# A transformer layer on one core: first chunk projected alone, the tail reordered, products of a zero tile in TensorE's gaps

## The chip, the core and the metric

The kernel runs on one core of one Trainium2 chip. The core has five engines that each follow a program of their own and meet at semaphores: TensorE (PE, matrix products; its weight loads are listed as PEld), VectorE (DVE), ScalarE (ACT), GpSimd (POOL) and SyncE (SP), whose queue issues the transfers. The metric is the device time of one execution in microseconds; the lower the better.

## The reference

One layer over 2048 tokens of width 128: linear attention with a second-order feature map, then a mixture of 12 experts in two steps, each followed by a residual and a layer norm. In short:

```python
def taylor_exp(x):                       # 16 -> 1 + 16 + 256 features
    x2 = (x[..., :, None] * x[..., None, :]).reshape(*x.shape[:-1], d * d) / r2
    return jnp.concatenate([ones, x / rrd, x2 / rd], axis=-1)
...
qf, kf = taylor_exp(q), taylor_exp(k)    # 16 heads of 16; values 64 wide
A = jnp.tril(jnp.einsum('bhnf,bhmf->bhnm', qf, kf))
y = jnp.einsum('bhnm,bhme->bhne', A, v)
z = 1.0 / (jnp.einsum('bhlf,bhlf->bhl', qf, jnp.cumsum(kf, axis=2)) + EPS)
x = _layernorm(x + (y * z[..., None]).transpose(0, 2, 1, 3).reshape(b, l, -1) @ Wo)
...
C1, C2, C3 = (route_combine_weights(x @ P_w.T, U, 3, TAU) for U in (U1, U2, U3))   # top 3 of 12, softmax
h = gelu(mixture(x, C1, W1))             # sum over e of C[:, e] * (x @ W[e].T)
x = _layernorm(x + mixture(h, C2, W2) + C3 @ b2)
```

## The kernel before

The tokens are worked in 16 chunks of 128. Chunk k goes through attention against a running state, the output projection, a norm, a transposition (x1) and the experts; the experts of chunk c = k - 1 run inside the loop step of chunk k, next to the scores of chunk n = k + 1. Each engine's program is written out by hand, so the order of calls in the source is the order on the engine. The engines wait on semaphores, of which each call raises one.

On TensorE a loop step (chunk(k), line 447) is: turn_x1(c), attend(k,0) with route(c) in its middle, query_features(n), attend(k,1), first(c,2) and first(c,0), turn_y, query_rest(n), first(c,1), grow_state, scores(n), project_y(k), turn(c), keys(n), a projection, grow_delta(k), values(n,0), bias2(c), values(n,1), and the three of second(c,u). first and second are the products with the expert weights, each in three parts of reduced precision (in_parts: high by high, high by low, low by high), so that w1, w2, x1 and the hidden layer are needed split into a high and a low part.

Ahead of the loop stand the projections of query and key. project_unit(U) (line 228) makes one of four units of a group of four chunks, 512 columns in one go; units 0 to 3 are made first, with VectorE and ScalarE copying them to SBUF (take_query_unit, take_unit), units 4 and on inside the loop. Then come query_features(0), query_rest(0), scores(0), keys(0), the two of values(0,u), and a small product for the routing weights. PSUM has eight banks: two, s01 (bank 0 and 1), for the state, four, named A, B, C and DB (together abcd), for nearly everything else, and two, EB and FB (ef), for attention. keys(0) goes to A and values(0) to C and B, banks which the masks of scores(0) must have read first. Unit 5 goes to A at the end of chunk 0.

w1 and w2 share one buffer, w_raw, with the weights of keys and values; w1 is loaded when those have been split, w2 when w1 has. ScalarE rounds w1 to its high part (line 629) and VectorE subtracts (line 886), GpSimd does both for w2 (lines 1113 and 1115) at the end of its step of chunk 0. x1T_all keeps the transposed x1 of all chunks.

After the loop the tail, with f = 14 and g = 15, finishes the last two chunks: on TensorE from line 512, on ScalarE from 751, on VectorE from 1002, on GpSimd from 1146. Three outputs are finished there: second_sum (line 928) adds up the scaled expert products, output_stats takes mean and variance on VectorE, output_deviation the inverse deviation on GpSimd, output scales on ScalarE.

Of the kernel before, what the change touches and what calls it, by code (L numbers as in the profile page):

```python
# [15 lines left out]
P = 128  # L16
# [62 lines left out]
def block_kernel(nc, x, xT, wqk, wkv, wo, p_w, uT, w1T, w2T, b2, consts, sents, out):  # L79
    with ExitStack() as ctx:  # L80
# [16 lines left out]
        w_raw = sb("w_raw", [D, NE * D])  # L97
# [19 lines left out]
        x1T_all = sb("x1T_all", [D, T])  # L117
# [28 lines left out]
        rs = sb("rs", [P, 1])  # L146

# [33 lines left out]
        pool_step, table_ready = sem("pool_step"), sem("table_ready")  # L181
        N_INIT_G = 5
# [18 lines left out]
        with nc.Block() as block_:  # L201
            @block_.sync
            def _(sp):

                sp.dma_start(wqk_sb[:], wqk).then_inc(in_qk, 16)
                sp.dma_start(xT_all[:, 0:GRP], xT[:, 0:GRP]).then_inc(in_qk, 16)
                sp.dma_start(cst[:], consts).then_inc(in_cst, 16)
                sp.dma_start(wkv_sb, wkv).then_inc(in_kv, 16)
                sp.dma_start(xT_all[:, GRP:T], xT[:, GRP:T]).then_inc(in_xT, 16)
                sp.dma_start(wo_sb[:], wo.rearrange("(t p) d -> p t d", p=P)).then_inc(in_wo, 16)  # L210
                sp.dma_start(x_all[:], x.rearrange("(c p) d -> p c d", p=P)).then_inc(in_x, 16)
# [6 lines left out]
                sp.wait_ge(w1_lo_ready, NU)  # L218
                sp.dma_start(w_raw[:], w2T).then_inc(in_w2, 16)
# [6 lines left out]
            def _(pe):  # L226

                def project_unit(U, dst):

                    G, u = U // 4, U % 4  # L230
                    if U == 0:
                        pe.wait_ge(in_qk, 32)
                    if U == 4:
                        pe.wait_ge(in_xT, 16)
                    nc.tensor.matmul(dst[:], wqk_sb[:, u], xT_all[:, G * GRP:(G + 1) * GRP],  # L235
                                     start=True, stop=True).then_inc(unit_done, 1)

                def wait_qk(n):

                    G = n // CPG  # L240
                    pe.wait_ge(qk_ready_v, 2)
                    pe.wait_ge(qk_ready, 2 + 4 * G)

                def query_features(n):

                    if n % CPG == 0:
                        wait_qk(n)
# [8 lines left out]
                    if n == 1:  # L256
                        pe.wait_ge(rw_ready, 1)
                    if n >= 2:
                        pe.wait_ge(z_ready, n - 1)
                    if n >= 2:  # L260
                        pe.wait_ge(dl_ready, n - 1)
                        pe.wait_ge(qk_ready, 4)
# [35 lines left out]
                def keys(n):  # L298

                    pe.wait_ge(at_ready, 2 * n + 1)  # L300
                    pe.wait_ge(x_parts_ready, 2 * n + 2)
                    if n == 0:
                        pe.wait_ge(wkv_ready, 2)
                    in_parts(A[:, 0:NH * DK], x_hi, x_lo, wkv_hi, wkv_lo, slice(NH * DV, NH * DV + NH * DK)).then_inc(k_done, 1)

                def values(n, u):

                    if u == 0:
                        pe.wait_ge(at_ready, 2 * n + 2)
# [880 lines left out]
```

## Time and profile before

| | |
|---|---|
| median of three runs | 417.2 us (415.93 to 417.47) |
| the profiled execution | 415.11 us, its span 413.3 us |
| TensorE busy (products, weight loads) | 372.7 us (90%), 282.9 us (68%) |
| VectorE, ScalarE, GpSimd busy | 270.6 (65%), 266.2 (64%), 137.2 us (33%) |
| mean granted clock of TensorE | 0.955 |

Times are counted from the start of the span. The granted clock is a share of 2.4 GHz, and it has two levels, 0.50 (1.2 GHz) and 1.00. A busy share tells little of a kernel in which each end is a chain of waits over several engines; there the stage lengths and what ended an idle stretch are to be read. A row of the windows view gives the engines in the order PE, PEld, DVE, ACT, POOL, and behind them the granted clock, the transfers' share and their GB/s.

### The profile page before, as it was taken

What the parts mean: (1) busy time and instruction counts of PE and PEld (TensorE: products, weight loads), DVE (VectorE), ACT (ScalarE), POOL (GpSimd) and SP (SyncE); (2) the same over time, 40 slices, a digit from 0 to 9 for tenths busy, and PEclk for the clock granted to TensorE, in tenths of its full rate; (3) what the DMA queues carried; (4) which work ended last, traced back from release to release, by engine and by line L of the source; (5) the groups of instructions that cost most, each with busy time, mean ns of one, the idle gap of its engine ahead of it and who ended that gap; (6) DMA issues with size and microseconds to landing.
All of it is one profiled execution on the core that took longest, in us unless ns stands there. A gap on an engine that the chain in (4) does not pass through costs nothing.

```text
span 413.3 us, 13227 instructions
## 1 busy us (share of the span) xinstructions
PE 372.7 (90%) x5519; PEld 282.9 (68%) x5519; DVE 270.6 (65%) x662; ACT 266.2 (64%) x531; POOL 137.2 (33%) x239
## 2 busy tenths in 40 slices
PE   5489799999999999999999999999999999997633
PEld 2257577777777777777777687777777777876521
DVE  3364157686767677686767677686767676776453
ACT  2466276767767677767777687667677676864431
POOL 2042905233151616233251616242251616102110
PEclk9688699999999999999999999999999999999866
DMA  8602000000000000000000000000000000000000
GB/s 256 189 2 78 2 4 1 3 9 3 8 2 2 10 2 8 3 7 3 8 4 8 2 3 8 2 8 4 9 2 10 2 2 10 2 8 8 0 6 6
DMA packets 5265, 7.26 MB, mean 18 GB/s; under 512 B 652, under 2 KB 3928, under 8 KB 5208
## 3 DMA queue, kind: packets, MB, share of 16 engines
q1 hardware_dynamic: 5208, 6.44, 5.0%
q8 instruction: 44, 0.72, 0.8%
q14 instruction: 13, 0.11, 0.1%
HBM read 5.39 MB, written 1.05 MB: 16 GB/s over the span
## 4 chain that ended last, share of the span: by engine, by line
PE 76%; ACT 14%; DVE 5%; issue 3%; POOL 1%; DMA 1%; SPq 0%; POOLq 0%; DVEq 0%; ACTq 0%
PE ef L337 8%; PE s L363 7%; PE ef L400 7%; PE ef L340 7%; PE abcd L294 6%; PE abcd L288 5%; PE abcd L296 4%; PE abcd L295 4%; PE abcd L266 4%; ACT prod L639 4%; ACT L621 4%; PE abcd L235 4%; PE ef L349 3%; PE ef L294 2%; ACT yT L600 2%
## 5 line engine op out<-in xcount | busy, mean ns | idle before, releaser
L1068 POOL TENSOR_TENSOR kf<-k 128x1088 f32<-128x1088 f32 x30 | 66.7, 2246 | 15.4 <-ACT k L681 14.9
L337 PE MATMUL ef<-st,qf 128*64 128x66 f32 x960 | 61.5, 227 | 2.2 <-issue 0.5
L340 PE MATMUL ef<-v,at 128*64 128x66 f32 x1024 | 62.6, 225 | 0.0
L337 PEld LDWEIGHTS ef<-st,qf 128*64 128x64 f32 x960 | 51.2, 140 | 8.1 <-issue 7.4
L340 PEld LDWEIGHTS ef<-v,at 128*64 128x64 f32 x1024 | 53.3, 140 | 0.1
L570 ACT ACTIVATE qf<-abcd,cst 128x1024 f32<-128x1024 f32 x32 | 33.9, 1111 | 26.1 <-PE abcd L266 26.1
L808 DVE SCALAR_TENSOR_TENSOR at<-abcd,cst 128x1024 f32<-128x1024 f32 x32 | 38.7, 1224 | 15.3 <-ACT abcd L583 15.3
L1073 POOL TENSOR_TENSOR ve<-mv,cst 128x1 f32<-128x1 f32 x16 | 3.1, 192 | 118.5 <-DVE mv L846 118.5
L583 ACT ACTIVATE abcd<-abcd,cst 128x1024 f32<-128x1024 f32 x32 | 34.5, 1083 | 11.3 <-PE abcd L288 11.3
L363 PEld LDWEIGHTS s<-v,kf 128*64 128x64 f32 x840 | 28.6, 138 | 18.5 <-issue 16.7
L890 DVE TENSOR_TENSOR prod<-ef,mix_all 128x512 f32<-128x512 f32 x29 | 20.1, 693 | 32.0 <-PE ef L296 32.0
L621 ACT ACT_TABLE_LOAD x31 | 39.8, 1283 | 1.3 <-PEq L1184 0.7
L588 ACT ACTIVATE v<-abcd 128x512 f32<-128x512 f32 x32 | 19.2, 601 | 26.8 <-PE abcd L296 26.7
L363 PE MATMUL s<-v,kf 128*64 128x66 f32 x840 | 34.9, 229 | 0.0
L400 PEld LDWEIGHTS ef<-wo_sb,yT 128*128 128x128 f32 x256 | 29.9, 192 | 6.2 <-issue 5.3
L400 PE MATMUL ef<-wo_sb,yT 128*128 128x128 f32 x256 | 32.9, 282 | 0.7 <-ACT yT L600 0.7
L890 DVE TENSOR_TENSOR prod<-abcd,mix_all 128x512 f32<-128x512 f32 x35 | 24.0, 691 | 14.0 <-PE abcd L296 12.7
L933 DVE TENSOR_REDUCE x_all<-prod 128x128 f32<-128x1792 f32 x16 | 32.2, 2011 | 0.1
L908 DVE TENSOR_REDUCE hsum<-prod 128x128 f32<-128x1536 f32 x16 | 28.1, 1753 | 0.5
L294 PE MATMUL abcd<-wkv_hi,x_hi 128*128 128x512 f32 (+1 forms) x47 | 21.9, 466 | 2.6 <-DVE at L808 2.5
L594 ACT ACTIVATE st<-s 128x455 f32<-128x455 f32 x30 | 16.1, 538 | 11.0 <-PE s L363 11.0
L801 DVE TENSOR_TENSOR yn<-ef,rden 128x512 f32<-128x512 f32 x32 | 22.1, 691 | 1.1
(132 smaller groups left out, 806.0 us busy)
## 6 DMA issues: line engine op xcount, KB each, us to landing
out<-x_all SPq DMA_DIRECT2D x16, 64.0 KB, 1.5
xT_all<-xT SPq DMA_DIRECT2D x1, 768.0 KB, 7.2
w_raw<-w1T SPq DMA_DIRECT2D x1, 768.0 KB, 4.3
w_raw<-w2T SPq DMA_DIRECT2D x1, 768.0 KB, 5.3
w_raw<-wkv SPq DMA_DIRECT2D x1, 640.0 KB, 5.1
wo_sb<-wo SPq DMA_DIRECT2D x1, 512.0 KB, 8.8
wqk_sb<-wqk SPq DMA_DIRECT2D x1, 256.0 KB, 2.7
xT_all<-xT SPq DMA_DIRECT2D x1, 256.0 KB, 3.1
```

The costliest lines, as they stand in the source:

```text
L294: nc.tensor.matmul(dst, xp_hi[:], w_hi[:, cols], start=True, stop=False)
L337: nc.tensor.matmul(ef[half, p, c:c + VW], qf[k % 2][:, h, half], st[:, h, :], start=first, stop=False, skip_group_check=True)
L340: mm = nc.tensor.matmul(ef[half, p, c:c + VW], at[:, h, half], v1[:, h, :], start=first and not k, stop=True, skip_group_check=True)
L363: mm = nc.tensor.matmul(s01[half, b, c:c + VW], kf[:, h, half], v1[:, h, :], start=(k == 0 and h == HPB * b), stop=True, skip_group_check= ...
L400: mm = nc.tensor.matmul(EB[:, 0:D], yT[:, j, :], wo_sb[:, j, :], start=(j == 0), stop=(j == NH * DV // P - 1))
L570: nc.scalar.activation(qf[n % 2][:, 8 * p:8 * p + 8, :], abcd[:, 2 * p:2 * p + 2, :].rearrange("p g (j n) -> p (g j) n", j=4), ACT.Square, ...
L583: nc.scalar.activation(pair, pair, ACT.Square, bias=one_col, scale=0.25).then_inc(sq_ready, 1)
L621: nc.scalar.activation(table_out[:, loads[0]:loads[0] + 1], table_probe[:], function)
L808: nc.vector.scalar_tensor_tensor(out=at[:, heads, :], in0=abcd[:, 2 * p:2 * p + 2, :].rearrange("p g (j n) -> p (g j) n", j=4), scalar=1.0 ...
L890: return nc.vector.tensor_tensor(prod[:, 2 * u:2 * u + 2].rearrange("p a d b -> p a b d"), src[:].rearrange("p (a b d) -> p a b d", a=2, b=2),
L933: nc.vector.reduce_sum(x1_all[:, c], prod2[:].rearrange("p a d b -> p d a b"), AX_XY).then_inc(y_ready, 1)
L1068: nc.gpsimd.tensor_tensor(out4, here, ahead, ALU.mult).then_inc(kp_ready, 1)
```

## The change

Start. The four units of group 0 are projected for the first chunk alone (project_first, 128 columns) and for the other three chunks inside chunk 0 (project_rest, 384 columns), with copies to match. keys(0) and values(0) have banks of their own (KEY_BANK, VALUE_BANKS) and no wait for the masks. Unit 4 moves to the middle of chunk 0 and unit 5 to the place of the later ones. The rounding and subtracting for w1 leave ScalarE and VectorE; GpSimd now does w1 and w2, in its step of chunk 0 before deviation(0). w2 has a buffer of its own, and x is loaded after w1.

Tail. On TensorE the second half of attention of chunk 15 comes after first(14,0) and one turn_y, turn_x1(15) goes ahead of bias2(14), and route(15) between the expert products of chunk 14. The statistics and sums of outputs 13 and 14 go later on VectorE, the sums in two halves of 64 columns; the deviations go later on GpSimd, output(13) and output(14) later on ScalarE.

keep_steady multiplies a tile of zeros by itself into a bank that nobody reads: four times around the features and keys of chunk 0, five times in the tail.

TensorE at the start, before. L235 are projections, L266 features, L277 the rest of them, L288 scores, L294 the first of the three parts of keys (256 columns) and values (512), L508 the routing weights, L340 attention:

```order
L235 MATMUL abcd<-xT_all,wqk_sb 128x512 x4
L266 MATMUL abcd<-qk,cst 128x512 x4
L277 MATMUL abcd<-qk,cst 32x128 x16
L288 MATMUL abcd<-qk 128x256 x8
L294 MATMUL abcd<-wkv_hi,x_hi 128x256
...
L508 MATMUL abcd<-uT_sb,pw_sb 128x36
L340 MATMUL ef<-v,at 64x66 x16
```

TensorE at the start, now. L245 is project_first, L233 keep_steady, L251 project_rest; L278, L289, L300, L306 and L354 are features, their rest, scores, the first part of values and keys, and attention:

```order
L245 MATMUL abcd<-xT_all,wqk_sb 128x128 x4
L278 MATMUL abcd<-qk,cst 128x512 x4
L233 MATMUL ef<-steady 128x512 x2
L289 MATMUL abcd<-qk,cst 32x128 x16
L233 MATMUL ef<-steady 128x256
L300 MATMUL abcd<-qk 128x256 x8
L306 MATMUL ef<-wkv_hi,x_hi 128x512
...
L306 MATMUL s<-wkv_hi,x_hi 128x256
...
L354 MATMUL ef<-v,at 64x66 x16
L251 MATMUL abcd<-xT_all,wqk_sb 128x384 x4
```

The projections are a quarter as long before the first features, the values come before the keys, and products of zeros stand where TensorE waits for ScalarE.

TensorE in the tail, before, from turn(14) on (L429 and L430); L438 is bias2, L294 with w_hi the first part of an expert product, L410 turn_x1, L415 route:

```order
L429 MATMUL ef<-cst,hh 128x128
L430 MATMUL ef<-cst,mix_all 12x128
L438 MATMUL ef<-b_sb,cT 128x128
L294 MATMUL abcd<-w_hi,hT_hi 128x512
...
L410 MATMUL abcd<-cst,x_all 128x128
L415 MATMUL abcd<-route_w,x1T_all 128x36
L294 MATMUL ef<-w_hi,x1T_hi 128x512
```

The same place now (L441 and L442, L450, L306, L422, L427):

```order
L441 MATMUL ef<-cst,hh 128x128
L442 MATMUL ef<-cst,mix_all 12x128
L233 MATMUL abcd<-steady 128x512
L422 MATMUL abcd<-cst,x_all 128x128
L450 MATMUL ef<-b_sb,cT 128x128
L306 MATMUL abcd<-w_hi,hT_hi 128x512
...
L427 MATMUL abcd<-route_w,x1T 128x36
...
L306 MATMUL ef<-w_hi,x1T_hi 128x512
```

turn_x1(15) now stands ahead of the bias, and route(15) behind the first expert product of chunk 14, not behind the third.

VectorE in the tail, before, from the routes of chunk 15 (L856); L864 to L873 find and mark the top three, L933 is the sum of output 14, L938 and L941 its statistics, L879 and L880 the routing sum, L890 scaling, L908 the sum of the hidden layer:

```order
L856 COPY z_all<-abcd 128x3x12
L864 MAX top_all<-z_all 128x8 x3
L871 TENSOR_REDUCE top_all<-sent_sb 128x3x5
L873 MATCH_REPLACE zm_all<-top_all,z_all 128x17 x3
L933 TENSOR_REDUCE x_all<-prod 128x128
L938 BN_STATS ostats<-x_all 128x6
L941 BN_AGGR omv<-ostats 128x2
L879 TENSOR_REDUCE wsum<-ex 128x3
L880 RECIPROCAL wr<-wsum 128x3
L890 TENSOR_TENSOR prod<-abcd,mix_all 128x2x2x128 x2
L908 TENSOR_REDUCE hsum<-prod 128x128
```

The same place now (L966 is a sum, in halves of 64):

```order
L892 COPY z_all<-abcd 128x3x12
L900 MAX top_all<-z_all 128x8 x3
L907 TENSOR_REDUCE top_all<-sent_sb 128x3x5
L909 MATCH_REPLACE zm_all<-top_all,z_all 128x17 x3
L920 TENSOR_TENSOR prod<-abcd,mix_all 128x2x2x128
L915 TENSOR_REDUCE wsum<-ex 128x3
...
L920 TENSOR_TENSOR prod<-s,mix_all 128x2x2x128 x2
L938 TENSOR_REDUCE hsum<-prod 128x128
...
L966 TENSOR_REDUCE x_all<-prod 128x64
```

The sum and statistics of output 14 have moved behind the hidden layer of chunk 15, and one scaling of chunk 14 stands ahead of the routing sum.

The core of the diff (moves that the rows above show are left out):

```diff
-        w_raw = sb("w_raw", [D, NE * D])
+        w_raw, w2_raw = sb("w_raw", [D, NE * D]), sb("w2_raw", [D, NE * D])
...
-        FIRST_BANKS = [(C, FB, B)] * (NCH - 2) + [(C, DB, B), (B, C, EB)]
-        SECOND_BANKS = [(DB, EB, C)] * (NCH - 2) + [(C, DB, B), (EB, B, DB)]
+        FIRST_BANKS = [(C, FB, B)] * (NCH - 2) + [(C, DB, B), (bank[0], bank[1], EB)]
+        SECOND_BANKS = [(DB, EB, C)] * (NCH - 2) + [(C, DB, B), (bank[0], DB, B)]
...
-        TURN_Y_BANKS = [(A, EB)] * NCH
+        KEY_BANK = [bank[0]] + [A] * (NCH - 1)
+        VALUE_BANKS = [(EB, bank[1])] + [(C, B)] * (NCH - 1)
+        TURN_Y_BANKS = [(A, EB)] * (NCH - 1) + [(A, bank[0])]
...
-                sp.dma_start(xT_all[:, 0:GRP], xT[:, 0:GRP]).then_inc(in_qk, 16)
+                sp.dma_start(xT_all[:, 0:P], xT[:, 0:P]).then_inc(in_qk, 16)
...
-                sp.dma_start(x_all[:], x.rearrange("(c p) d -> p c d", p=P)).then_inc(in_x, 16)
...
                 sp.dma_start(w_raw[:], w1T).then_inc(in_w1, 16)
-                sp.wait_ge(w1_lo_ready, NU)
-                sp.dma_start(w_raw[:], w2T).then_inc(in_w2, 16)
+                sp.dma_start(x_all[:], x.rearrange("(c p) d -> p c d", p=P)).then_inc(in_x, 16)
+                sp.dma_start(w2_raw[:], w2T).then_inc(in_w2, 16)
...
+                def keep_steady(dst, columns):
+
+                    nc.tensor.matmul(dst[:, 0:columns], steady[:, 0:P], steady[:, 0:columns], start=True, stop=True)
...
+                def project_first(u, dst):
+
+                    if u == 0:
+                        pe.wait_ge(in_qk, 32)
+                    nc.tensor.matmul(dst[:, 0:P], wqk_sb[:, u], xT_all[:, 0:P], start=True, stop=True).then_inc(unit_done, 1)
+
+                def project_rest(u, dst):
+
+                    if u == 0:
+                        pe.wait_ge(in_xT, 16)
+                    nc.tensor.matmul(dst[:, P:GRP], wqk_sb[:, u], xT_all[:, P:GRP], start=True, stop=True).then_inc(unit_done, 1)
...
                 def keys(n):
 
-                    pe.wait_ge(at_ready, 2 * n + 1)
+                    if n:
+                        pe.wait_ge(at_ready, 2 * n + 1)
...
                     attend(k, 0)
+                    if k == 0:
+                        for u in range(4):
+                            if u % 2 == 0:
+                                pe.wait_ge(at_ready, u // 2 + 1)
+                            project_rest(u, abcd[:, u])
                     query_features(n)
...
                     attend(k, 1)
+                    if k == 0:
+                        project_unit(4, bank[1])
...
-                    if k == 0:
-                        pe.wait_ge(kd_ready, 2)
-                        project_unit(5, A)
...
+                pe.wait_ge(z_ready, g + 1)
+                for _ in range(3):
+                    keep_steady(A, 512)
                 pe.wait_ge(b2_ready, f + 1)
                 turn(g)
+                keep_steady(A, 512)
                 bias2(g)
...
-                    if k == 0:
-                        for u in range(NU):
-                            expert_weights_high(u)
...
+                    if k == 0:
+                        take_unit(4, bank[1])
...
                     normalize(k, 0)
+                    if k == 0:
+                        take_query_unit(0, 5, slice(P, GRP))
+                        key_diagonal(0)
...
                     take_x(k + 1)
+                    if k == 0:
+                        for u in ORDER:
+                            first_weights(u)
+                        for u in ORDER2:
+                            second_weights(u)
...
+                def first_weights(u):
+
                     if u == ORDER[0]:
+                        pool.wait_ge(in_w1, 16)
+                    cols = slice(u * EU * D, (u + 1) * EU * D)
+                    nc.gpsimd.tensor_copy(w1_hi[:, cols], w_raw[:, cols]).then_inc(w1_hi_ready, 1)
+                    pool.wait_ge(w1_hi_ready, ORDER.index(u) + 1)
+                    nc.gpsimd.tensor_tensor(w1_lo[:, cols], w_raw[:, cols], w1_hi[:, cols], ALU.subtract).then_inc(w1_lo_ready, 1)
```

## Rows read from the trace of the kernel before

**Rows 1.** Windows, the start: stretch, its length, busy time (instructions) by engine, granted clock.

```profile
4.29:10.18 5.89, 5.16 (x9) 2.09 (x9) 3.67 (x6) 1.20 (x2) 2.13 (x4) 1.00 0.97 324
10.18:17.17 6.99, 3.74 (x56) 1.77 (x56) 1.28 (x1) 2.81 (x3) 0.00 (x0) 0.78 0.92 284
17.17:25.30 8.13, 5.59 (x44) 4.12 (x44) 4.90 (x7) 4.11 (x6) 3.84 (x2) 0.56 0.01 4
25.30:30.72 5.42, 3.82 (x64) 2.51 (x60) 3.67 (x9) 4.21 (x7) 1.31 (x3) 1.00 0.00 0
30.72:41.38 10.66, 10.66 (x159) 7.83 (x159) 4.91 (x11) 6.78 (x10) 2.15 (x3) 0.84 0.22 75
41.38:45.53 4.15, 1.50 (x3) 0.48 (x3) 1.08 (x3) 2.07 (x4) 4.07 (x4) 0.91 0.00 0
45.53:71.37 25.84, 25.45 (x358) 19.93 (x357) 13.84 (x38) 14.69 (x32) 11.56 (x16) 0.88 0.01 3
71.37:94.52 23.15, 22.76 (x356) 17.46 (x357) 16.53 (x42) 16.39 (x34) 8.39 (x15) 1.00 0.02 5
```

**Rows 2.** Windows, the tail.

```profile
369.20:374.17 4.97, 3.23 (x74) 2.91 (x75) 4.73 (x16) 1.83 (x3) 1.57 (x5) 1.00 0.00 0
374.17:383.13 8.96, 8.27 (x106) 6.86 (x107) 4.65 (x11) 4.68 (x11) 0.90 (x4) 1.00 0.03 9
383.13:390.88 7.75, 5.16 (x16) 3.56 (x16) 3.07 (x8) 3.65 (x10) 0.76 (x2) 0.78 0.00 0
...
396.23:402.04 5.81, 1.36 (x5) 0.70 (x5) 3.33 (x4) 2.27 (x8) 0.00 (x0) 0.51 0.04 11
402.04:406.26 4.22, 4.21 (x10) 2.81 (x9) 0.98 (x2) 1.15 (x4) 0.00 (x0) 0.50 0.00 0
406.26:411.37 5.11, 0.00 (x0) 0.00 (x0) 3.19 (x4) 0.49 (x1) 1.01 (x3) 0.83 0.00 0
```

**Rows 3.** Line 235 up to 12 us: nanoseconds least/median/most, first and last start.

```profile
L235 PE MATMUL abcd<-xT_all,wqk_sb x8: 592/654/1223, 4.3 to 8.8; 128*128 128x512 f32 x8
```

**Rows 4.** Chain of waits, the start: start, length, engine, what it writes, line.

```profile
11.44 2.13 ACT qf L570 x2
...
15.04 2.13 PE abcd L288 x16
...
18.32 2.37 DVE at L808 x2
...
28.63 1.55 ACT w_hi L629 x3
...
32.31 2.02 PE abcd L288 x16
...
42.11 0.43 DVE kf L826
...
43.75 1.27 ACT qk L563 x2
```

**Rows 5.** Windows: key diagonal (DVE), normalize (DVE), three splits of w2 (POOL).

```profile
21.41:22.76 1.35, 1.35 (x5) 1.06 (x4) 1.28 (x4) 0.35 (x1) 1.30 (x1) 0.50 0.00 0
25.42:26.55 1.13, 1.13 (x14) 0.37 (x16) 1.06 (x3) 0.04 (x1) 1.05 (x3) 1.00 0.00 0
44.33:50.04 5.71, 4.88 (x69) 4.37 (x69) 0.52 (x4) 1.37 (x5) 5.47 (x7) 0.54 0.01 3
```

**Rows 6.** Timeline, GpSimd at the start: start, length, instruction, [idle before <-releaser].

```profile
21.46 4.46 POOL L1068 TENSOR_TENSOR kf<-k 128x1088 f32<-128x1088 f32 x2 [14.94 <-ACT k L681]
```

**Rows 7.** Timeline, the tail.

```profile
374.17 0.47 PE L294 MATMUL abcd<-w_hi,x1T_hi 128*128 128x512 f32 x1 [1.68 <-POOL x1T_lo L1106]
...
392.08 1.28 ACT L621 ACT_TABLE_LOAD   x1
392.15 2.01 DVE L933 TENSOR_REDUCE x_all<-prod 128x128 f32<-128x1792 f32 x1
...
396.23 1.15 ACT L639 ACTIVATE prod<-ef,mix_all 128x128 f32<-128x128 f32 x4 [2.65 <-POOL mix_all L1101]
```

More of the change, by code:

```diff
@@ L468, in chunk @@
                         first(c, 1)
-                    grow_state(k, 0, range(3, HPB))
+                    grow_state(k, 0, range(3 if k else 0, HPB))
                     scores(n)
                     project_y(k)
+                    if k == 0:
+                        pe.wait_ge(qk_ready, 6)
                     grow_state(k, 1)
@@ L494, in chunk @@
                         second(c, 0)
-                    if k == 0:
-                        pe.wait_ge(kd_ready, 2)
-                        project_unit(5, A)
-                for U in range(4):
-                    project_unit(U, abcd[:, U])
+                pe.wait_ge(steady_ready, 1)
+                for u in range(4):
+                    project_first(u, abcd[:, u])
                 query_features(0)
+                keep_steady(FB, 512)
+                keep_steady(FB, 512)
                 query_rest(0)
+                keep_steady(FB, 256)
                 scores(0)
-                keys(0)
                 values(0, 0)
                 values(0, 1)
-                pe.wait_ge(in_routers, 16 * 3)
-                nc.tensor.matmul(DB[:, 0:NR * NE], pw_sb[:], uT_sb[:], start=True, stop=True).then_inc(rw_done, 1)
+                keys(0)
+                keep_steady(FB, 256)
                 for k in range(LAST):
@@ L563, in take_unit, with take_first, take_rest @@
                             last = nc.scalar.activation(qk[G % 2][:, 2 * u + e, :], src[:], ACT.Copy, scale=parity[e])
+                        last.then_inc(qk_ready, 1)
+                def take_first(u):
+                    act.wait_ge(unit_done, u + 1)
+                    nc.scalar.activation(qk[0][:, 2 + u, 0:P], abcd[:, u, 0:P], ACT.Copy).then_inc(qk_ready, 1)
+                def take_rest(u):
+                    act.wait_ge(unit_done, 4 + u + 1)
+                    if u >= 2:
+                        nc.scalar.activation(qk[0][:, 2 + u, P:GRP], abcd[:, u, P:GRP], ACT.Copy).then_inc(qk_ready, 1)
+                    else:
+                        for e in range(2):
+                            last = nc.scalar.activation(qk[0][:, 2 * u + e, P:GRP], abcd[:, u, P:GRP], ACT.Copy, scale=parity[e])
                         last.then_inc(qk_ready, 1)
@@ L767, in _ @@
                 gelu(g)
+                take_hidden(g)
+                output(f - 1)
+                second_products(g)
                 output(f)
-                take_hidden(g)
-                second_products(g)
                 output(g)
@@ L926, in second_mult, with second_sum @@
                       .then_inc(prod2_v, 1)
-                def second_sum(c):
+                def second_sum(c, half=None):
+                    cols = slice(0, D) if half is None else slice(half * D // 2, (half + 1) * D // 2)
                     dve.wait_ge(prod2_v, 2 * c + 2)
```

171 lines of the change are left out of this document (82 added, 89 removed).

## The prediction

> **What bounds the kernel now.** I read the page first: TensorE is busy for 90% of the span, but the first three and the last four of the 40 slices are thin. I then cut both ends into stages with the windows view, each stage ending where a step of TensorE begins, and followed the chain of waits and the timeline inside them. In [rows 1] the reader is to see that the start, from the first product at 4.29 to the attention of chunk 1 at 45.53, lasts 41.2 us, and that chunk 1 then needs 25.84 us at a mean clock of 0.88 where chunk 2 needs 23.15 at 1.00. The chunks after that (TensorE busy 22.76 of 23.15) hold nothing that this change moves, so the middle is taken as unchanged. The tail, from 369.20 to 411.37, takes 42.2 us, and in the stages of it that [rows 2] shows TensorE is busy for 22.2 of 36.8: a chain over four engines, not an engine, sets it. A clock of 1.00 is 2.4 GHz and 0.50 is 1.2 GHz. So three things are to be had: waits at the start, waits at the end, and stretches at the lower level.
>
> **The start, stage by stage.**
>
> Stage 4.29 to 10.18. The four projections of 512 columns are eight passes, 1.2 us at the longest and 0.6 at the shortest, starting between 4.3 and 8.8 [rows 3]. So TensorE began at 1.2 GHz, though the view says 1.00 there: seven steps in 4.5 us, four of them double, give 0.41 and 0.82 a pass. Now they have 128 columns. I take 2.0 us for the eight; the bounds are a quarter of the old time, 1.3, and, were the weight loads to bind, 2.6. The copies of the query features on VectorE shrink the same way, and what they wait for becomes the constants. The first product starts some 0.5 us sooner, 192 KB less at the 324 GB/s of [rows 1]. features(0) starts at 6.5, not 10.18: **-3.7** (bounds -3.1 and -4.4).
>
> Stage 10.18 to 17.17: the same four steps. The two squares on ScalarE (2.13 us, [rows 4]) now hide two products of the tile of zeros, four passes of 512 columns: 1.7 us at the upper level, and 3.4 at the lower, when they would end 1.3 late and hold query_rest(0). features(0) lies earlier and so is now the one at the lower level (+1.1), while scores(0), 2.1 us there [rows 4], is at the upper one (-1.1). **0** (bounds -1.1 and +1.3).
>
> Stage 17.17 to 25.30: keys(0) and values(0) leave the path, since they have banks of their own and no longer wait for the masks. What stays is the path over ScalarE and VectorE to the key diagonal, for which features(1) waits: squares 1.1 (17.17 to the mask's start at 18.32), the values' copy that now stands between them 0.64 (half of the 1.27 of [rows 4]), squares 1.1, mask 1.2 (half of 2.37), normalize 1.13 and key diagonal 1.35 [rows 5], and between these the 384 columns left of query unit 0, two instructions that I put at 0.55 each, less than the values' copy of 512. That is 7.6 with the handing over, against 8.13: **-0.5**. The rest of the projections lies beside it and leaves TensorE idle for some 1.5 us.
>
> Stage 25.30 to 30.72: the roundings of w1 on ScalarE (1.55, [rows 4]) go, two copies of unit 4 (1.27) come in the same place: **-0.2**. Stage 30.72 to 41.38: its scores, 2.02 us [rows 4], ran at the lower level (mean 0.84 in [rows 1]); at the upper one half of that comes back, and a little beside it: **-1.2**. The three heads of grow_state moved here hide under the rest squares.
>
> Stage 41.38 to 45.53: unit 5 was projected last, into the bank that turn_x1(0) needs, and its copy (1.27 from 43.75, [rows 4]) ended just before attention. It now goes ahead of the values. What is late next is the key diagonal, which ended at 42.54, 1.16 after the values; with turn_x1 some 1.6 are left of 4.15: **-2.5**. Together -8.1, and attention of chunk 1 begins at about 37.4. Stage 45.53 to 71.37: if the level is not lost before it, chunk 1 takes chunk 2's time, **-2.6**.
>
> GpSimd pays for this: it splits both w1 and w2 ahead of deviation(0). Three such pairs took 5.71 [rows 5], so six take 11.4. They begin at about 22.8 (the keys' copy at 17.5, 4.46 of key products [rows 6], 0.8 of x) and end at 34.2. The variance is there at about 33.4 by the same order, so deviation(0) comes 0.8 late, but norm(0) stands on VectorE behind add_delta until about 35.5, which covers that. Beyond it each microsecond on GpSimd delays norm(0), the key diagonal queued behind it, and turn_x1(0). On SyncE's queue the load of x now stands behind w1, issued at about 9.5 and needed at 32. Both are costed at nothing.
>
> **The tail.** first(14,2) waited until 374.17 for the low part of x1 [rows 7], which stands in GpSimd's program behind the deviation of output 13. That goes to the end, and half of output 13's sum (2.01 us for a whole one, [rows 7]) fills VectorE's wait for attention. first(14) then follows attention at 372.5 at once, turn_y and attend shift with it, and the output projection ends at 381.0, not 383.13: **-2.1**. From there the norm of chunk 15 waits for the other half sum, 1.0, but route(15) now comes after one expert product of chunk 14 and not after all three, which took some 4 us at the lower level (as the last three did, 4.22 in [rows 2]). z(15) is done at about 385.8 instead of 390.88: **-3.0** more.
>
> The sum of output 14, 2.01 us at 392.15, no longer stands ahead of the routing sum; mixing weights come at 388.6, not 396.2. What is late next is ScalarE: second_products(14) 1.15, a table load of 1.28 with its probe, then first_products(15) [rows 7]. These are queued from the exponential at 387.0 on, so the products start at 389.65 and not at 396.23: **-1.5** more, -6.6 in all. The hidden layer and the bias run at the upper level behind one more product of zeros (5.3 against 5.81, **-0.5**), the last three expert products likewise (2.3 against 4.22, **-1.9**); the last stage has output 14's statistics ahead of the last multiplication (5.55 against 5.11, **+0.4**). The three products of zeros behind first(15), 2.6 us, end at 392.0, 0.9 before the activation. Tail: **-8.6**.
>
> **Sum.** -8.1 - 2.6 - 8.6 = -19.3, plus 0.8 that I charge for part of a stretch at the lower level (below): -18.5. The profiled execution took 415.1, so it becomes 396.6; the median of the three runs before is 2.1 above it, and the forecast is 417.2 - 18.5, about 398.5.
>
> **The clock.** The level fell in the gap from 41.38 to 45.53 (TensorE busy 1.50 of 4.15) and in that of 396.23 to 402.04 (1.36 of 5.81), but held through 369.20 to 374.17, where TensorE waited 1.68 us [rows 1, 2, 7]. The new gaps, 1.5 ahead of features(1) and 1.6 ahead of turn_x1(0), are nearest to the one that held. The Trainium skill (TensorE: Matmul & The Clock Gate, Part 1, "What's actually happening") says that the moment at which the level rises, counted from the kernel's start, differs between runs; one execution cannot show that, and by this rule the stage from 10.18 could come out anywhere between its bounds.
>
> **Rivals.** (A) The level is lost in a gap all the same. Ahead of chunk 1 that costs up to the 2.6 of that stage; in the tail, where between the output projection and the experts of chunk 14 only transposes, one product of zeros and a bias run, about 0.9 on route(15). Both together: 402. For it speaks that the level fell within the stage from 30.72, just after the transposes of y. The Trainium skill (same page, "Part 4: PE-mode transpose") says that transposes do not bring the upper level as other products do; by it the tail's part of this rival is the likelier, and the time is 0.9 above the forecast. (B) Products of zeros do not count: the change does not do what it says for the clock, and only its reordering stays. Then scores(0) and the experts of chunks 14 and 15 run as before (+1.1, +0.9, +0.5, +1.9), and the three products of zeros take 5.2 us and hold turn(15) by 1.7: 404.5. No row of before has such a product. The Trainium skill (same page and part) ties the level to how busy the engine was; by it B falls. (C) Slower than before: GpSimd becomes the bound at the start. Its price is what the six pairs take beyond about 12 us; to eat the 18.5 and 2 more they would have to take over 32, 5.4 a pair instead of 1.9. Against it, the 1.9 is of these very shapes, though VectorE was nearly idle beside them (0.52 busy of 5.71, [rows 5]). Time by then: 419 and more. (D) It goes better: the level rises early, and the executions miss the 2.1 that set the median above the profile: 394 to 396.
>
> **How the numbers follow.** Forecast 398.5, with its own range 396 to 400.5: 0.52. A 0.25, B 0.08, D 0.10, C or another new wait that eats most of it 0.05. The range 393.5 to 404 leaves out C, B and little else, some 0.15. A measurement tells 0.5%, 2.1 us, from no change; every case but C lies far beyond: faster 0.95, same 0.02, slower 0.03.
>
> **What would show it.** features(1) near 21 and attention of chunk 1 near 37.5; a clock of 1.00 from about 10 on; GpSimd's last split ending before 35; first(14,2) at once after attention; the products of zeros all inside waits. The prediction is wrong if TensorE is in products of zeros while the activation or the squares are already done, if deviation(0) ends after 35.5, or if the clock falls between 37 and 42 or in the last 30 us.

## The result, and the profile after

| | before | changed |
|---|---|---|
| median of four runs | 417.19 us (415.93 to 417.47) | 395.76 us (393.79 to 396.69) |
| ratio to before | | 0.9486, 95% interval 0.9444 to 0.9527 |
| profiled execution, its span | 415.11, 413.3 us | 395.37, 393.6 us |
| mean granted clock | 0.955 | 0.996 |

The change takes 21.4 us off the median and 19.7 off the profiled execution. Of the runs further down, one execution of e2_start_only, the one whose trace was kept, took 852.41 us in a slow state; no reading rests on that trace, and the other five lie between 404.66 and 405.63 us.

First the windows of the changed kernel that answer to [rows 1], cut at the same events: first product, features(0), end of scores(0), features(1), query_rest(1), end of the values, attention of chunks 1, 2 and 3.

```profile
3.69:6.80 3.11, 2.05 (x8) 1.76 (x9) 1.13 (x4) 0.55 (x2) 2.06 (x4) 1.00 0.92 291
6.80:14.43 7.63, 7.33 (x62) 2.94 (x62) 2.32 (x2) 2.80 (x3) 0.00 (x0) 1.00 0.86 279
14.43:22.00 7.57, 6.38 (x55) 4.29 (x52) 5.65 (x10) 5.60 (x10) 3.70 (x2) 1.00 0.78 260
22.00:27.13 5.13, 4.50 (x53) 2.86 (x53) 1.91 (x5) 3.93 (x6) 4.89 (x7) 1.00 0.00 0
27.13:36.62 9.49, 9.48 (x171) 7.14 (x171) 4.56 (x10) 6.76 (x10) 9.09 (x12) 1.00 0.01 2
36.62:38.15 1.53, 0.24 (x2) 0.15 (x2) 1.08 (x3) 0.81 (x2) 1.53 (x2) 1.00 0.00 0
38.15:61.31 23.16, 22.74 (x357) 17.49 (x357) 13.84 (x38) 14.66 (x32) 9.04 (x12) 1.00 0.01 3
61.31:84.45 23.14, 22.74 (x356) 17.47 (x357) 16.53 (x42) 16.37 (x34) 8.36 (x15) 1.00 0.02 5
```

Attention of chunk 1 begins 7.38 us sooner (45.53 to 38.15), and chunk 1 now takes chunk 2's time, 23.16 for 23.14. One stage became longer: from features(0) to the end of scores(0) it is 7.63, in [rows 1] 6.99. Then the windows of its tail that answer to [rows 2]; the fourth is the stage that [rows 2] leaves out, 5.35 us before:

```profile
358.97:362.20 3.23, 3.16 (x75) 2.89 (x75) 1.06 (x5) 2.73 (x6) 0.71 (x2) 1.00 0.00 0
362.20:370.69 8.49, 8.15 (x107) 6.81 (x105) 6.64 (x19) 3.25 (x8) 0.82 (x3) 1.00 0.01 2
370.69:375.07 4.38, 3.04 (x13) 1.85 (x14) 2.97 (x8) 2.69 (x7) 1.21 (x3) 1.00 0.00 0
375.07:378.71 3.64, 3.64 (x17) 2.93 (x17) 3.28 (x17) 2.66 (x7) 1.07 (x4) 1.00 0.00 0
378.71:383.85 5.14, 4.11 (x12) 1.50 (x10) 4.56 (x8) 2.30 (x9) 1.02 (x3) 1.00 0.00 0
383.85:386.20 2.35, 2.35 (x10) 1.61 (x9) 1.41 (x4) 1.21 (x5) 0.00 (x0) 1.00 0.13 35
386.20:391.62 5.42, 0.00 (x0) 0.00 (x0) 3.49 (x7) 0.98 (x2) 2.00 (x6) 0.86 0.05 14
```

The clock is 1.00 in every stage in which TensorE works, where [rows 2] had 0.78, 0.51 and 0.50. From the start of attention of chunk 15 to the end the tail is 9.5 us shorter. With 7.4 at the start, 2.7 in chunk 1 and 0.2 in between that makes the 19.75 by which the last output ends sooner (411.37 to 391.62).

The longer stage, by the timeline of TensorE in the changed kernel (start, length, instruction, idle before and its releaser). L245 is project_first, L278 features, L233 products of zeros, L289 the rest features, L300 scores; the last two rows are features(1) and turn_x1(0), which the account of the prediction needs:

```profile
3.69 2.05 PE L245 MATMUL abcd<-xT_all,wqk_sb 128*128 128x128 f32 x8 [3.69 <-DMA xT_all<-xT]
6.80 2.09 PE L278 MATMUL abcd<-qk,cst 32*128 32x512 f32 x8 [1.06 <-DVE qk L824]
8.82 3.18 PE L233 MATMUL ef<-steady 128*128 128x512 f32 x4
11.93 0.50 PE L289 MATMUL abcd<-qk,cst 32*32 32x128 f32 x32
...
13.36 1.15 PE L300 MATMUL abcd<-qk 32*128 32x256 f32 x16 [0.30 <-ACT qx L620]
...
22.00 1.14 PE L278 MATMUL abcd<-qk,cst 32*128 32x512 f32 x8 [1.05 <-DVE kf L862]
...
37.91 0.30 PE L422 MATMUL abcd<-cst,x_all 128*128 128x128 f32 x1 [1.30 <-DVE kf L862]
```

And the two rows of ScalarE and VectorE that go with it, the squares and the copies of the queries:

```profile
9.02 2.12 ACT L613 ACTIVATE qf<-abcd,cst 128x1024 f32<-128x1024 f32 x2 [2.97 <-PE abcd L278]
```

```profile
5.62 1.13 DVE L824 TENSOR_SCALAR qk<-abcd,cst 128x128 f32<-128x128 f32 x4 [4.23 <-DMA cst<-consts]
```

The windows say 1.00 from 3.69 on, but the durations say otherwise, as in [rows 3]: features(0) takes 2.09 us where features(1) takes 1.14, and the four passes of zeros take 0.8 each where the six in the tail, from 378.43, take 2.74 together, 0.46 each. The products of zeros end at 12.0, the squares ended at 11.14: query_rest(0) is held by the filler.

### The profile page after: what moved, and what is told of

Its sections match the earlier page's. It is cut to its first block, busy times and chain, and to the rows that moved or that the text cites. A ratio compares the mean times of both kernels' runs of the same rounds, so it can differ in the third digit from the quotient of the medians.

```text
span 393.6 us, 13306 instructions
## 1 busy us (share of the span) xinstructions
PE 369.3 (94%) x5545; PEld 280.0 (71%) x5545; DVE 267.8 (68%) x664; ACT 265.2 (67%) x533; POOL 142.3 (36%) x245
## 3 DMA queue, kind: packets, MB, share of 16 engines
HBM read 5.39 MB, written 1.05 MB: 16 GB/s over the span
## 4 chain that ended last, share of the span: by engine, by line
PE 77%; ACT 13%; DVE 5%; issue 3%; DMA 1%; SPq 0%; POOL 0%; POOLq 0%; DVEq 0%; ACTq 0%
PE ef L351 8%; PE s L377 8%; PE ef L414 7%; PE ef L354 7%; PE abcd L306 6%; PE abcd L278 5%; PE abcd L300 4%; PE abcd L308 4%; ACT L664 4%; PE abcd L307 4%; ACT prod L675 4%; PE ef L363 3%; PE abcd L238 2%; PE ef L306 2%; PE abcd L393 2%
## 5 line engine op out<-in xcount | busy, mean ns | idle before, releaser
L351 PE MATMUL ef<-st,qf 128*64 128x66 f32 x960 | 59.9, 224 | 2.1 <-issue 0.2
L354 PE MATMUL ef<-v,at 128*64 128x66 f32 x1024 | 61.1, 222 | 0.1
L351 PEld LDWEIGHTS ef<-st,qf 128*64 128x64 f32 x960 | 50.2, 137 | 7.7 <-issue 6.9
L354 PEld LDWEIGHTS ef<-v,at 128*64 128x64 f32 x1024 | 52.2, 137 | 1.3 <-issue 1.3
L1111 POOL TENSOR_TENSOR ve<-mv,cst 128x1 f32<-128x1 f32 x16 | 3.0, 189 | 104.6 <-DVE mv L882 104.6
L631 ACT ACTIVATE v<-abcd 128x512 f32<-128x512 f32 x30 | 18.0, 600 | 25.1 <-PE abcd L308 25.0
L966 DVE TENSOR_REDUCE x_all<-prod 128x128 f32<-128x1792 f32 (+1 forms) x18 | 32.5, 1804 | 0.0
L938 DVE TENSOR_REDUCE hsum<-prod 128x128 f32<-128x1536 f32 x16 | 28.1, 1753 | 1.1 <-ACT prod L675 0.5
L920 DVE TENSOR_TENSOR prod<-abcd,mix_all 128x512 f32<-128x512 f32 x33 | 22.7, 691 | 8.1 <-PE abcd L308 8.1
L675 ACT ACTIVATE prod<-abcd,mix_all 128x128 f32<-128x128 f32 x60 | 17.3, 379 | 6.5 <-issue 3.8
```

Of the source, the lines that this page charges most:

```text
L351: nc.tensor.matmul(ef[half, p, c:c + VW], qf[k % 2][:, h, half], st[:, h, :], start=first, stop=False, skip_group_check=True)
L354: mm = nc.tensor.matmul(ef[half, p, c:c + VW], at[:, h, half], v1[:, h, :], start=first and not k, stop=True, skip_group_check=True)
L675: last = nc.scalar.activation(prod1[:, EU + j // 2, :, j % 2], src[:, j * D:(j + 1) * D], ACT.Copy, scale=mix_all[:, c, 0, 2 * EU + j:2 * ...
L920: return nc.vector.tensor_tensor(prod[:, 2 * u:2 * u + 2].rearrange("p a d b -> p a b d"), src[:].rearrange("p (a b d) -> p a b d", a=2, b=2),
L966: last = nc.vector.reduce_sum(x1_all[:, c, cols], prod2[:, :, cols].rearrange("p a d b -> p d a b"), AX_XY)
```

## The experiments

Each median stands beside one for the kernel before, run on the same chip: 417.2 for e1 to e4, 417.3 for e5 to e8, 416.4 for e9 to e12.

**The parts apart.** e1_no_zeros is the changed kernel without its nine products of zeros (and without the tile); e2_start_only has the changed start and the tail of before; e3_tail_only the start of before and the changed tail, with its five products; e4_ones puts ones in the tile.

e1, and e4:

```diff
-                keep_steady(FB, 512)
...
-                keep_steady(A, 512)
```

```diff
-                nc.vector.memset(steady[:], 0.0).then_inc(steady_ready, 1)
+                nc.vector.memset(steady[:], 1.0).then_inc(steady_ready, 1)
```

e2 against the changed kernel (the tail put back on every engine), and e3 against the kernel before (the tail moved on every engine):

```diff
-                keep_steady(A, 512)
-                turn_x1(g)
...
+                turn_x1(g)
+                route(g)
...
+                second_sum(f)
+                output_stats(f)
```

```diff
+                turn_x1(g)
...
+                route(g)
...
+                for _ in range(3):
+                    keep_steady(A, 512)
```

> The changed kernel without any of its nine products of zeros. Theory (they hold TensorE's upper level through the gaps): the granted clock falls below 1.00 at the start and in the tail, and the time is 399 to 403 us: scores(0) +1.1, route(15) +0.9, hidden layer and bias +0.5, the last three expert products +1.9, less the 0.8 by which the products held query_rest(0), and up to 2.6 more if the level is lost ahead of chunk 1. Rival (products of zeros do not count, the reordering did it all): the clock stays at 0.996 and the time at 395 to 396 us.

> The changed kernel with the whole tail of the kernel before. Theory (two ends that do not touch each other): the start and chunk 1 give 7.4 and 3.0 us, so 406.8 us, and the tail from the last attention on takes 42 us as before. Rival (the ends share the gain, for instance through the clock's state at the end of the start): under 404 or over 410 us.

> The kernel before with the whole tail of the changed kernel, its five products of zeros included. Theory: the tail gives 9.4 us alone, so 407.8 us, and what e2 and e3 gain adds up to the whole gain of 21.4 us within 1.5 us. Rival (no sum): the two gains miss it by over 3 us.

> The changed kernel with ones in the tile instead of zeros. Theory (what counts is that the engine works, not on what): 395 to 396.5 us and a mean clock of 0.996. Rival (values matter: with zeros the level is held less surely): a higher clock or earlier rise, and under 394.5 us.

| | median | ratio, interval |
|---|---|---|
| e1_no_zeros | 399.64 | 0.9595 (0.9568 to 0.9623) |
| e2_start_only | 405.17 | 0.9720 (0.9695 to 0.9745) |
| e3_tail_only | 406.69 | 0.9766 (0.9734 to 0.9797) |
| e4_ones | 396.07 | 0.9501 (0.9476 to 0.9526) |

The two ends add up: 12.0 and 10.5, 22.5 for 21.4. Each gave more than expected (405.17 for 406.8, 406.69 for 407.8), and the sum is 1.1 above the whole, within the 1.5 that e3 allowed. Without the products of zeros 3.9 us come back, so the moves alone are worth some 17.5. Ones do what zeros do, within the spread of the runs. No run takes the moves of the start apart: what each of them gave is read from the lengths of the stages. The trace of e1 shows where the 3.9 lie. Its scores(0), the row of turn_x1(15), and its windows in the tail:

```profile
12.31 2.09 PE L300 MATMUL abcd<-qk 32*128 32x256 f32 x16 [0.91 <-ACT qx L612]
...
374.05 0.33 PE L422 MATMUL abcd<-cst,x_all 128*128 128x128 f32 x1 [1.32 <-DVE x_all L879]
```

```profile
376.00:379.00 3.00, 3.00 (x9) 2.32 (x8) 2.68 (x15) 2.20 (x6) 1.08 (x4) 0.50 0.00 0
379.00:386.40 7.40, 3.29 (x14) 2.17 (x13) 5.85 (x9) 2.94 (x10) 1.03 (x3) 0.96 0.00 0
386.40:389.50 3.10, 3.10 (x8) 2.07 (x7) 1.23 (x4) 1.15 (x4) 0.00 (x0) 0.50 0.07 21
```

scores(0) is back at the lower level, but features(1) starts only 0.7 later (22.72): nothing holds query_rest(0), and in this execution the constants came sooner, features(0) at 6.26 and not at 6.80. From features(0) to features(1) it takes 16.46 us for 15.20, so the products give some 1.3 at the start. In the tail the level is lost twice, in the expert products of chunks 14 and 15, and from attention of chunk 15 to the end it takes 2.5 us more than with the products.

**The filler at the start.** e6_short_filler takes one of the two products behind features(0) away. e5_warm_early moves products to where TensorE waits for transfers:

```diff
                 pe.wait_ge(steady_ready, 1)
+                keep_steady(FB, 512)
                 for u in range(4):
                     project_first(u, abcd[:, u])
+                keep_steady(FB, 256)
                 query_features(0)
                 keep_steady(FB, 512)
-                keep_steady(FB, 512)
+                keep_steady(FB, 256)
```

> The changed kernel with its first products of zeros moved: one of 512 columns ahead of the first projection, where TensorE waits for the transfer, one of 256 behind the projections, where it waits for the constants and copies, and 512 and 256 columns in place of 512 and 512 behind features(0). In the trace of the changed kernel features(0) takes 2.09 us at the lower level from 6.80, and the two products behind it run at the lower level too (3.18 us) and hold query_rest(0) until 11.93, about 0.75 after the squares. Theory 1: the level goes up with what TensorE did before, so work put earlier lifts it earlier: features(0) takes about 1.1 (1.0 saved) and query_rest(0) follows the squares at once (0.75 saved), 1.8 in all, about 394. Rival: these stretches do not move with the products, or the time at the start is taken back by the wait of chunk 0 for GpSimd's splits: 395.5 to 396.5, as the changed kernel.

> The changed kernel with one product of zeros of 512 columns behind features(0) instead of two. Theory 1: the 0.75 us by which the products at the lower level hold query_rest(0) come back, but with less work behind it TensorE may have scores(0) at the lower level again (2.1 instead of 1.15): between 395.0 (held and level up) and 396.1 (level late). Rival: the products of zeros hold nothing that matters, since what follows waits for ScalarE anyway: no change at all, 395.8, and features(1) at 22.0 as in the changed kernel.

e6: 395.23 us (0.9487, 0.9461 to 0.9514); e5: **393.74 us** (393.43 to 394.39; 0.9452, 0.9428 to 0.9477), 2.0 below the changed kernel by the medians and 1.4 by the ratios. The intervals of these two ratios overlap, and e6 has the changed kernel's ratio; what the two runs gain is read from the traces. In e6 query_rest(0) follows the squares at once, scores(0) keeps its 1.15, and features(1) starts at 21.22, 0.78 sooner; the median moves by 0.5. From features(0) to the end of scores(0) it takes 6.91 us in e6 and 5.94 in e5, for 7.63. TensorE in e6, then in e5:

```profile
8.76 2.08 PE L233 MATMUL ef<-steady 128*128 128x512 f32 x2
11.13 0.51 PE L289 MATMUL abcd<-qk,cst 32*32 32x128 f32 x32 [0.30 <-ACT qf L612]
```

```profile
3.65 2.07 PE L245 MATMUL abcd<-xT_all,wqk_sb 128*128 128x128 f32 x8
5.51 0.81 PE L233 MATMUL ef<-steady 128*128 128x256 f32 x2
6.52 1.14 PE L278 MATMUL abcd<-qk,cst 32*128 32x512 f32 x8 [0.20 <-DVE qk L826]
7.59 1.56 PE L233 MATMUL ef<-steady 128*128 128x512 f32 x4
9.97 0.52 PE L289 MATMUL abcd<-qk,cst 32*32 32x128 f32 x32 [0.82 <-ACT qf L615]
```

In e5 the level is up before features(0), which takes 1.14; turn_x1(0) comes at 35.96 and not at 37.91; 0.28 of that is that the constants came sooner in this execution (the copies start at 5.34, not 5.62). e10 below, with the same start, has features(0) at 1.31 and a median of 393.52. So work put earlier lifted the level earlier.

**GpSimd's splits.** e7_gp_less and e9_gp_mid move the three pairs for w2 away from deviation(0), behind the key products of chunk 1 or into a wait in the step of chunk 1; e8_gp_more adds two pairs. e7 (e9 has the last three lines with k == 1, behind the mixing weights), and e8:

```diff
-                        for u in ORDER2:
-                            second_weights(u)
...
+                    if k == 0:
+                        for u in ORDER2:
+                            second_weights(u)
```

```diff
+                        for u in ORDER2[0:2]:
+                            cols = slice(u * EU * D, (u + 1) * EU * D)
+                            step(nc.gpsimd.tensor_copy(prodx[:, cols], w2_raw[:, cols]))
+                            step(nc.gpsimd.tensor_tensor(prodx[:, cols], w2_raw[:, cols], w2_hi[:, cols], ALU.subtract))
```

> The changed kernel with the three pairs of splits of w2 (5.7 us on GpSimd) taken from ahead of deviation(0) to behind the key products of chunk 1. Theory 1 (the prediction's cover): deviation(0) then comes some 0.4 to 1.5 us sooner, but norm(0) still waits on VectorE behind add_delta, which ended at 36.2 in the trace of the changed kernel; attention of chunk 1 stays at 38.1 and the time at 395.8, or a little above if the splits delay GpSimd's work in chunk 1. Rival: the splits do hold the start: attention of chunk 1 comes about 1 us sooner, 394.8.

> The changed kernel with two further pairs of splits (1.9 us each, 3.8 us in all, into a tile that nobody reads) on GpSimd ahead of deviation(0). Theory 1: deviation(0), which ended at 35.67, ends at 39.5; norm(0) had 0.4 us of cover, so norm(0), the key diagonal queued behind it on VectorE and turn_x1(0) come 3.4 us later: 399.2, and the longer gap of TensorE may cost up to 1 us more at the lower level. Rival: chunk 0 has more slack than the queue on VectorE shows, and only part of it arrives: 396 to 398.

> The changed kernel with the three pairs of splits of w2 in GpSimd's step of chunk 1, behind the mixing weights of chunk 0, where GpSimd waits 11.5 us in the trace of the changed kernel. With the splits behind the key products of chunk 1 (e7_gp_less) attention of chunk 1 began 0.62 us sooner, as much as features(1) did, so nothing was gained at deviation(0), and the time rose because the low part of x1 stood behind the splits (45.46 for 40.78). Theory 1: the cover is real and that cost is now gone: 395.8 within 0.6, as the changed kernel. Rival: splits anywhere but at the start delay something else of chunk 1, or six pairs ahead of deviation(0) did cost: 397 or more, or 394.8.

e7: 400.83 us (0.9617, 0.9590 to 0.9645), a miss: 5 slower than expected. e8: 401.48 (0.9634, 0.9607 to 0.9660), 2.3 above its expectation. e9: 395.34 (0.9507, 0.9480 to 0.9534), as the changed kernel. First GpSimd and VectorE in the changed kernel, then the same in e9 (L1111 is the first step of deviation(0), L871 add_delta, L887 norm(0)):

```profile
33.62 1.27 POOL L1162 TENSOR_TENSOR w_lo<-w_raw,w_hi 128x512 fp32r<-128x512 f32 x1
34.85 0.19 POOL L1111 TENSOR_TENSOR ve<-mv,cst 128x1 f32<-128x1 f32 x1
35.12 0.55 POOL L1112 TENSOR_TENSOR rs<-ve,cst 128x1 f32<-128x1 f32 x1
...
35.32 0.88 DVE L871 SCALAR_TENSOR_TENSOR sx<-abcd,cst,sx 128x260 f32<-128x260 f32 x2
36.11 0.40 DVE L887 TENSOR_SCALAR x_all<-ef,mv,rs 128x128 f32<-128x128 f32 x1
```

```profile
34.57 0.19 POOL L1111 TENSOR_TENSOR ve<-mv,cst 128x1 f32<-128x1 f32 x1 [4.90 <-DVE mv L882]
...
35.82 0.87 DVE L871 SCALAR_TENSOR_TENSOR sx<-abcd,cst,sx 128x260 f32<-128x260 f32 x2
36.61 0.40 DVE L887 TENSOR_SCALAR x_all<-ef,mv,rs 128x128 f32<-128x128 f32 x1
```

In both norm(0) follows add_delta without a wait, whether GpSimd had been idle for 4.90 us or not at all: the cover is real. e7 has no such wait either, but what GpSimd makes behind the splits comes late: the low part of x1 at 45.46 and not at 40.78, and right behind it the shifted logits (L1127). ScalarE's exponential waits 7.82 us for these, and the squares of chunk 2 stand behind it on ScalarE, at 46.29 and not at 42.51. The rows of GpSimd, ScalarE and TensorE from e7:

```profile
45.46 0.46 POOL L1144 TENSOR_TENSOR x1T_lo<-x1T,x1T_hi 128x128 fp32r<-128x128 f32 x1
...
46.16 0.23 ACT L658 ACTIVATE ex<-ex 128x36 f32<-128x36 f32 x1 [7.82 <-POOL ex L1127]
46.29 2.10 ACT L613 ACTIVATE qf<-abcd,cst 128x1024 f32<-128x1024 f32 x2
...
48.45 0.80 PE L306 MATMUL abcd<-w_hi,x1T_hi 128*128 128x512 f32 x1 [3.61 <-ACT qf L613]
```

TensorE loses 3.61 us there. The squares end that wait, not the low part of x1, which was there 2.5 us before. The product behind it takes 0.80 for 0.5: the level is gone as well. That was a new wait of the experiment, in the place to which I moved the work. e8 shows the other side of the cover, on VectorE and TensorE:

```profile
39.60 0.41 DVE L888 TENSOR_SCALAR x_all<-ef,mv,rs 128x128 f32<-128x128 f32 x1 [3.73 <-POOL rs L1113]
...
41.41 0.40 PE L423 MATMUL abcd<-cst,x_all 128*128 128x128 f32 x1 [5.12 <-DVE kf L863]
```

The 3.5 us by which turn_x1(0) comes later are as expected (3.4). But its wait is now 5.12 us long, not 1.30, and TensorE goes on at the lower level for some 3.5 us (granted clock 0.51 from 41.41 to 44.00, 0.85 from there to 47.00); from turn_x1(0) to query_rest(2) it needs 11.75 us, not 10.29. That second 1.5 is what the expectation had capped at 1.

**The tail.** e11_route_late puts route(15) behind all three expert products of chunk 14 again. e10_warm_table is e5 with the table load of the tail moved. e10 (against e5), and e11:

```diff
-                load_table(ACT.Gelu)
                 first_products(g)
+                load_table(ACT.Gelu)
                 gelu(g)
```

```diff
-                route(g)
                 second(f, 1)
                 second(f, 0)
+                route(g)
```

> e5_warm_early, with the first expert products of chunk 15 on ScalarE ahead of the gelu table load and not behind it. In the trace of the changed kernel these products start at 378.71, right behind the load (377.31, 1.28 us, and its probe), though their mixing weights were there at 377.94; the sum of the hidden layer on VectorE waits 0.55 us for them. Theory: they start at about 378.0 and the sum comes 0.55 sooner, the load then runs beside it, 393.74 - 0.5 = 393.2. Rival: the load only moves and the activation waits for it: 393.7 or more.

> The changed kernel with route(15) behind all three expert products of chunk 14 again, as in the kernel before, not behind the first. These two products take 1.4 us at the upper level (374.77 to 376.15). Theory 1: the exponential, second_products(14), the table load and first_products(15) stand in a queue on ScalarE, so the products start some 1.2 us later: 397.0. Rival: the table load hides it and ScalarE is not the bound there: 395.8. By the prediction's term (3.0 us, which had the three products at the lower level): 398.8.

e11: 396.58 us (0.9550, 0.9516 to 0.9584), 0.8 slower by the medians, 2.7 by the ratios. Between the same two rows of its trace, hidden layer of chunk 14 to that of chunk 15 (L684, 370.82 to 382.78), it takes 11.96 us for 10.56 in the changed kernel: 1.4, the length of the two products, and not the 3.0 of the prediction's term. e10, against e5: 393.52 us (392.87 to 393.71; 0.9456, 0.9430 to 0.9483), 0.2 below e5, which the runs can't tell from nothing. ScalarE in the changed kernel and in e10:

```profile
377.31 1.28 ACT L664 ACT_TABLE_LOAD   x1
...
378.71 1.13 ACT L675 ACTIVATE prod<-ef,mix_all 128x128 f32<-128x128 f32 x4
381.72 0.31 ACT L684 ACTIVATE hh<-hsum 128x128 f32<-128x128 f32 x1 [1.87 <-DVE hsum L938]
```

```profile
376.39 1.16 ACT L677 ACTIVATE prod<-ef,mix_all 128x128 f32<-128x128 f32 x4 [0.67 <-POOL mix_all L1141]
377.57 1.28 ACT L666 ACT_TABLE_LOAD   x1
...
379.63 0.31 ACT L686 ACTIVATE hh<-hsum 128x128 f32<-128x128 f32 x1 [0.56 <-DVE hsum L940]
```

The products now wait for their weights alone, and from the copy of the hidden layer of chunk 14 (370.44; in the changed kernel 372.02) to the activation it takes 9.19 for 9.70 us. The half microsecond is in the trace and too small for the medians. The Trainium skill (ScalarE: Activation LUTs, "Table sets: the hidden batching unit") says that cheap functions, copies among them, are in every table set; the trace of e10 agrees: the scaled copies of L677 run at 1.16 us behind the exponential's table with no load between.

**The products in the old order.** e12_zeros_in_before is the kernel before with five of them and nothing moved.

```diff
+                pe.wait_ge(steady_ready, 1)
...
                 query_features(0)
+                keep_steady(FB, 512)
+                keep_steady(FB, 512)
                 query_rest(0)
+                keep_steady(FB, 256)
                 scores(0)
+                keep_steady(FB, 512)
+                keep_steady(FB, 512)
```

> The kernel before with products of zeros alone, nothing moved: two of 512 columns behind features(0), one of 256 behind the rest features, two of 512 behind scores(0). Theory 1: the products hold TensorE's level, so scores(0), 2.13 us at the lower level before, takes 1.1, and what follows up to 25.30 (granted clock 0.56) gains little since it waits: 415 to 416.2. Rival: in the old order the level is lost again before scores(1), or what is won is waited for elsewhere: 417.2, no change.

414.08 us, ratio 0.9940 (0.9912 to 0.9968), 2.3 faster by the medians and 2.5 by the ratio, slightly more than expected. Its scores(0) take 1.15, and the clock from 17.17 to 25.30, 0.56 in [rows 1], is 1.00; scores(1) at 30.96 are still at the lower level:

```profile
16.20 1.15 PE L294 MATMUL abcd<-qk 32*128 32x256 f32 x16 [0.28 <-ACT qx L589]
...
23.96 1.14 PE L272 MATMUL abcd<-qk,cst 32*128 32x512 f32 x8
...
30.96 2.09 PE L294 MATMUL abcd<-qk 32*128 32x256 f32 x16
```

From features(0), at 11.34, to the end of scores(0) it takes 5.93 us for 6.99, and from there to features(1) 6.69 for 8.13: together the 2.5. The expectation gave the second stage little because it waits. But from keys(0) at 19.59 to features(1) at 25.30 TensorE itself was the path in the kernel before, busy for 5.59 us of 5.71 at a granted clock of 0.59; in e12 the same steps take 4.15 us. So five products at the start are worth 2.5 in the old order, all nine are worth 3.9 beside the moves, and the larger part of the 21.4 is the shorter chains.

## Why the prediction was right, and which steps were not

The forecast was 398.5, the time is 395.8, inside the range, 0.2 below the likeliest case (396 to 400.5) and within rival D's 394 to 396. D's first half did not come: features(0) and the products behind it ran at the lower level. By steps:

| step | forecast | measured |
|---|---|---|
| features(0), from 10.18 | -3.7 (at 6.5) | -3.4 (at 6.80) |
| to the end of scores(0) | 0 | **+0.64** |
| to features(1) | -0.5 | -0.56 |
| to query_rest(1) | -0.2 | -0.29 |
| to the end of the values | -1.2 | -1.17 |
| to attention of chunk 1 | -2.5 | -2.62 |
| chunk 1 | -2.6 | -2.68 |
| tail: to the end of the output projection | -2.1 | -2.2 |
| to z(15) | -3.0 | -3.4 |
| to the first products of chunk 15 | -1.5 | -1.7 |
| hidden layer and bias | -0.5 | -0.7 |
| last three expert products | -1.9 | -1.9 |
| last stage | +0.4 | +0.3 |
| charge for the lower level | +0.8 | **0** |

**The stage of features(0) to scores(0)** is the step that missed most, with the charge below, and it showed what the text had named as a sign of being wrong: products of zeros ran while the squares were already done. Its bound "and 3.4 at the lower, when they would end 1.3 late" was the case: 3.18 us, 0.8 late. The value 0 took the upper level for them, although the same sentences put features(0), just ahead of them, at the lower one. With one product less (e6) the stage lasts 6.91 us, what the 0 had; with the level up before it (e5) 5.94, near the bound of -1.1. **features(0)** came 0.3 later than worked out because the constants were there only at 5.6; the eight passes took 2.05 for the 2.0.

**When the level rises** was left to bounds, with the rule of the Trainium skill (TensorE: Matmul & The Clock Gate, Part 1, "What's actually happening") that the moment differs between runs. The runs agree: the same four passes of zeros behind features(0) took 3.18 us in the changed kernel, 2.83 and 3.01 in e7 and e8, and 3.78 in e9, kernels whose start on TensorE is the same. So the size of this miss is partly chance: in e9 query_rest(0) follows features(0) after 5.73 us, for 5.13 in the changed kernel.

**The charge of 0.8** for rival A was not paid: the waits of 1.05 ahead of features(1) and 1.30 ahead of turn_x1(0) left the level up, in e1 too, where no product of zeros stands near. In the tail rival A's mechanism is real, but the change forestalls it: in e1, after a wait of 1.32, a transposition and a bias, the level falls at 376, and with one product of zeros in that gap it does not. A wait as long, 1.30 ahead of turn_x1(0), left it up, so the length of one wait does not decide it. Nor was the price right: in e1 the level falls only behind route(15), which costs nothing of the 0.9 that A put there (z(15) comes 4.39 us behind the output projection, for 4.38); the cost lies in the products behind. Rival B is refuted by e1 (3.9 us back without the products) and e12 (2.5 us by them alone). **Rival C** had the right queue. The six pairs took 11.5 us (23.41 to 34.89), as forecast. deviation(0) ended at 35.67, past the 35.5 that stood there as a sign of being wrong; it did no harm, as add_delta on VectorE ended at 36.2 and not at 35.5. e8 shows that beyond about 0.4 us of cover each microsecond on GpSimd arrives, and costs more than itself once the level is lost.

**The tail** gave 9.5 for 8.6, all terms within 0.4; but e11 shows that the 3.0 on route(15) is not its place in the order alone: at the upper level that is worth 1.4, the rest is what the three products ahead of it took longer at the lower level in the kernel before (3.76 us from 386.07, in e11 2.18). **The sum**: start, chunk 1 and tail with 0.2 in between, made 19.75 for the 19.3 worked out. That this is so near is partly luck: the start gave 0.7 less than its 8.1, the tail 0.9 more than its 8.6. No 0.8 came off, and the median lies 0.4 above the profiled execution, not 2.1. The last is the larger part of the 2.7 that the forecast was too high (417.2 - 18.5 is 398.7, which the text gives as about 398.5), and was rival D's second half.

## What to carry to other kernels

At a kernel's ends, cut the profile into stages between steps of the busiest engine, and price each by the chain of waits in it; here the terms of the stages held within 0.7 us each. Work that only keeps TensorE busy pays where it ends before what the next step waits for, and its own length has to be taken at the level at which TensorE then is; put it first where nothing else can run. Work moved to an idle engine is free only up to what stands beside it in the next engine's queue, and behind it in its own: the same three pairs cost nothing in two places and 5 us in a third.

## What was not expected of the hardware

The same products of zeros alone, in an order whose waits stay, gave 2.5 us (e12), though only 1 to 2 was worked out, since TensorE itself was the path behind the scores. And a longer wait costs twice: 3.5 us of delay in e8 brought 4.9 in the span and 5.7 by the medians, as TensorE came back at the lower level (turn_x1(0) 0.40 us for 0.30).
